# Group-norm and a summed 1x1 convolution in two layers: layer 0's weights ahead of x, an eight-step statistics chain, another job order, shorter warm-ups

## The edit

Layer 0's weights and bias are issued on ScalarE's DMA queue as its first instructions, and no longer on SyncE's queue behind x[1]; layer 1's go behind x[3] (before: x[2]). VectorE sums layer 0's taps ahead of the square of x[0] (before: behind its low part). The chain has 8 steps on VectorE (before 11): the mean is no longer copied, its square is taken by ScalarE, the inverse variance is written once, and intermediate results lie in SBUF. The warm-ups are 6, 0 and 2 matmuls (before 14 and 14), the statistics matmul of chain 0 comes ahead of the channel sums of job 0. ORDER, BATCHES (11 again), the slot tables and SPREAD are new. Layer 1's weights are turned in job 1's turn (before job 2's).

```diff
...
-ORDER = "00001001001100100111000011111111"
-BATCHES = (((0, 1), ()), ((2,), ()), ((3,), ()), ((4,), (0, 1)), ((5, 6), ()),
-           ((7,), (2, 3)), ((8, 9), (4,)), ((10, 11), (5, 6, 7)), ((12, 13, 14, 15), ()), ((), (8, 9, 10, 11)),
-           ((), (12, 13, 14, 15)))
-HI0_SLOTS = (-1, -1, 0, 0, 2, 3, 3, 4, 4, 6, 6, 9, 12, 14, 14, 16)
-SQUARE0_SLOTS = (-1, -1, -1, 0, 1, 2, 3, 5, 7, 8, 10, 11, 12, 13, 15, 16)
-SQUARE1_SLOTS = (1, 2, 3, 5, 6, 8, 9, 11, 17, 19, 19, 20, 23, 24, 24, 25)
-HI1_ON_ACT = (14,)
+ORDER = '00000011001100110011100110011111'
+BATCHES = (((0,), ()), ((1,), ()), ((2, 3), ()), ((4, 5), (0, 1)), ((6, 7), (2, 3)), ((8, 9), (4, 5)), ((10, 11), (6, 7)), ((12, 13), (8, 9)), ((14, 15), (10, 11)), ((), (12, 13)), ((), (14, 15)))
+HI0_SLOTS = (-1, -1, -1, 0, 0, 1, 4, 5, 8, 9, 13, 13, 15, 17, 18, 19)
+SQUARE0_SLOTS = (-1, -1, 0, 0, 1, 1, 3, 4, 6, 6, 10, 12, 14, 17, 18, 20)
+SQUARE1_SLOTS = (2, 2, 3, 5, 7, 9, 11, 12, 14, 16, 21, 21, 25, 25, 27, 28)
+HI1_ON_ACT = (15,)
 HI1_AHEAD = 2
...
 S_RING = 2
-SPREAD = (0.5, 0.75)
-W0_AFTER, W1_AFTER = 1, 2
-WARM_UP = (14, 14)
-W1_SLOT = 2
+SPREAD = (0.6, 0.95)
+W1_AFTER = 3
+EARLY = 2
+WARM_UP = (6, 0, 2)
+W1_SLOT = 1
+SUM1_SLOT = 0
 S_BANKS = 3
...
-STEPS = ("mean", "squared mean", "variance", "guarded variance", "inverse", "mean W 1", "kept inverse", "bias of s",
-         "correction", "std", "beta")
+STEPS = ("variance", "guarded variance", "inverse", "bias of s", "mean W 1", "correction", "std", "beta")
 WINDOW = 7
...
             start, gaps = GAPS * (fed + 1), GAPS * (first - fed - 1)
-            assert n == 0 or fed < first - 1
+            assert n == 0 or fed < first - 1, (n, fed, first)
             share = SPREAD[gaps > GAPS] * gaps / len(STEPS)
...
         self.columns = columns
...
+        self.mean_squares = {p: [n for n, chain in enumerate(self.chains) if n > 0 and chain[0] + 1 == p]
+                             for p in range(len(self.jobs))}
         self.roots = {(p, i): [] for p in range(len(self.jobs)) for i in range(2)}
...
             if n > 0:
...
-        mean = sb("mean", [C, plan.columns])
         squared_mean = sb("squared_mean", [C, plan.columns])
...
         var = sb("var", [C, plan.columns])
...
-        names = ("var", "inverse", "correction", "std")
-        chain_ps = stat_ps[:, 64:64 + len(names) * 16].rearrange("p (i k) -> p i k", k=16)
+        correction = sb("correction", [C, plan.columns])
+        std = sb("std", [C, plan.columns])
+        raw_var = sb("raw_var", [C, plan.columns])
...
         w_loaded = [sem(f"w_loaded{l}") for l in range(LAYERS)]
...
         step_done = sem("step_done")
+        mean_squared = sem("mean_squared")
         root_ready = sem("root_ready")
...
         def wait(e, s, value):
...
-            def load_w(l, w, b):
-                sp.dma_start(w_in[:, l], w.rearrange("(o k) c -> o (k c)", k=TAPS)).then_inc(w_loaded[l], 16)
-                sp.dma_start(b_in[:, l], b.rearrange("(o k) -> o k", k=TAPS)).then_inc(w_loaded[l], 16)
             for g in range(GROUPS):
                 sp.dma_start(x_sb[:, g], x[g]).then_inc(x_loaded[g], 16)
-                if g == W0_AFTER:
-                    load_w(0, w0, b0)
                 if g == W1_AFTER:
-                    load_w(1, w1, b1)
+                    sp.dma_start(w_in[:, 1], w1.rearrange("(o k) c -> o (k c)", k=TAPS)).then_inc(w_loaded[1], 16)
+                    sp.dma_start(b_in[:, 1], b1.rearrange("(o k) -> o k", k=TAPS)).then_inc(w_loaded[1], 16)
...
                 sp.wait_ge(added, UNITS * (slot[1, g] + 1))
...
+            def square_mean(n):
+                of, at = span(n)
+                act.wait_ge(stat_ready, n + 1)
+                nc.scalar.activation(squared_mean[:, of], stat_ps[:, at], ACT.Square).then_inc(mean_squared, 1)
             def take_root(n):
...
                 wait_step(act, n, "guarded variance")
...
+            act.dma_start(w_in[:, 0], w0.rearrange("(o k) c -> o (k c)", k=TAPS)).then_inc(w_loaded[0], 16)
+            act.dma_start(b_in[:, 0], b0.rearrange("(o k) -> o k", k=TAPS)).then_inc(w_loaded[0], 16)
             nc.scalar.preload_act_table(ACT.Sqrt)
-            for kind, layer, g in plan.act[-1]:
+            early = plan.act[-1]
+            for kind, layer, g in early[:EARLY]:
                 if kind == "hi":
...
             weights_hi(0)
+            for kind, layer, g in early[EARLY:]:
+                if kind == "hi":
+                    split_hi(layer, g)
+                else:
+                    square(layer, g)
+            square_mean(0)
             take_root(0)
...
                 if p == W1_SLOT:
...
                 scale_sums(p)
+                for n in plan.mean_squares[p]:
+                    square_mean(n)
                 for n in plan.roots[p, 0]:
...
                 for kind, layer, g in plan.act[p]:
...
             warm_up(WARM_UP[0])
-            channel_sums(0)
             pe.wait_ge(ident_ready, 2)
             turn_weights(0)
+            warm_up(WARM_UP[1])
             add_channels(0)
+            warm_up(WARM_UP[2])
+            channel_sums(0)
             for n, chain in enumerate(chains):
...
                     add_channels(n)
-            warm_up(WARM_UP[1])
             for p in range(len(jobs)):
...
                 products(p, 0)
...
                 mean_ps, mean_sq = stat_ps[:, 0:k], stat_ps[:, k:2 * k]
-                ps = {key: chain_ps[:, j, 0:k] for j, key in enumerate(names)}
-                if name == "mean":
-                    dve.wait_ge(stat_ready, n + 1)
-                    op = nc.vector.tensor_copy(mean[:, of], mean_ps)
-                if name == "squared mean":
-                    wait_step(dve, n, "mean")
-                    op = nc.vector.tensor_tensor(squared_mean[:, of], mean_ps, mean[:, of], ALU.mult)
                 if name == "variance":
-                    wait_step(dve, n, "squared mean")
-                    op = nc.vector.tensor_tensor(ps["var"], mean_sq, squared_mean[:, of], ALU.subtract)
+                    dve.wait_ge(mean_squared, n + 1)
+                    op = nc.vector.scalar_tensor_tensor(out=raw_var[:, of], in0=mean_sq, scalar=EPS,
+                                                        in1=squared_mean[:, of], op0=ALU.add, op1=ALU.subtract)
                 if name == "guarded variance":
                     wait_step(dve, n, "variance")
-                    op = nc.vector.tensor_scalar(var[:, of], ps["var"], 0.0, EPS, ALU.max, ALU.add)
+                    op = nc.vector.tensor_scalar(var[:, of], raw_var[:, of], EPS, None, ALU.max)
                 if name == "inverse":
                     wait_step(dve, n, "guarded variance")
-                    op = nc.vector.reciprocal(ps["inverse"], var[:, of])
+                    op = nc.vector.reciprocal(inv_var[:, of], var[:, of])
+                if name == "bias of s":
+                    wait_step(dve, n, "inverse")
+                    op = nc.vector.scalar_tensor_tensor(out=s_bias[:, of], in0=inv_var[:, of], scalar=-float(C),
+                                                        in1=mean_ps, op0=ALU.mult, op1=ALU.mult)
                 if name == "mean W 1":
...
                             op = nc.vector.tensor_scalar(mean_w[:, to], stat_ps[:, part], w_row[:, l:l + 1], None, ALU.mult)
-                if name == "kept inverse":
-                    wait_step(dve, n, "inverse")
-                    op = nc.vector.tensor_copy(inv_var[:, of], ps["inverse"])
-                if name == "bias of s":
-                    wait_step(dve, n, "inverse")
-                    op = nc.vector.scalar_tensor_tensor(out=s_bias[:, of], in0=ps["inverse"], scalar=-float(C),
-                                                        in1=mean[:, of], op0=ALU.mult, op1=ALU.mult)
                 if name == "correction":
-                    wait_step(dve, n, "inverse")
                     dve.wait_ge(root_ready, 2 * (n + 1))
-                    op = nc.vector.scalar_tensor_tensor(out=ps["correction"], in0=ps["inverse"], scalar=-0.5,
+                    op = nc.vector.scalar_tensor_tensor(out=correction[:, of], in0=inv_var[:, of], scalar=-0.5,
                                                         in1=squared_root[:, of], op0=ALU.mult, op1=ALU.mult)
...
                     wait_step(dve, n, "correction")
-                    op = nc.vector.scalar_tensor_tensor(out=ps["std"], in0=ps["correction"], scalar=1.5,
+                    op = nc.vector.scalar_tensor_tensor(out=std[:, of], in0=correction[:, of], scalar=1.5,
                                                         in1=root[:, of], op0=ALU.add, op1=ALU.mult)
...
                     wait_step(dve, n, "std")
...
                             op = nc.vector.scalar_tensor_tensor(
-                                out=beta[:, to], in0=chain_ps[:, names.index("std"), part],
-                                scalar=b_sum[:, l:l + 1], in1=mean_w[:, to], op0=ALU.mult, op1=ALU.subtract)
```

(7 more changed lines are left out.)

## The program it belongs to

```python
def _L0_conv_ref(x, offsets, tumor_center, kernel_w, kernel_b):
    # x: (4, 128, 192, 192); kernel_w: (128 * 7, 128)
    kern = jnp.einsum('bchw,fc->bfhw', x, kernel_w) + kernel_b[None, :, None, None]
    kern = kern.reshape(B, O, K, H, W)
    return jnp.einsum('bchw,bokhw->bohw', x, kern)

def _gn(v, G=32, eps=1e-5):        # groups lie along the last axis (W): 6 columns each
    B_, H_, W_, C_ = v.shape
    g = v.reshape(B_, H_, W_, G, C_ // G)
    m = jnp.mean(g, axis=(1, 2, 4), keepdims=True)
    s = jnp.var(g, axis=(1, 2, 4), keepdims=True)
    return ((g - m) / jnp.sqrt(s + eps)).reshape(v.shape)

x = x + _L0_conv_ref(_gn(x), ..., L0_conv_kernel_w, L0_conv_kernel_b)
x = x + _L1_conv_ref(_gn(x), ..., L1_conv_kernel_w, L1_conv_kernel_b)
```

## Baseline

| what | value |
|---|---|
| time, median of 3 | 142.63 us (142.19 to 144.15) |
| profiled execution: span on the page | 139.2 us (cores 133.5 to 139.5) |
| busy: VectorE, TensorE, ScalarE, GpSimd | 117.2, 116.6, 102.1, 100.2 us |
| chain that ended last, largest shares | VectorE 55%, TensorE 22% |
| granted TensorE clock, mean of each die | 0.931 and 0.940 |
| idle of VectorE ahead of its multiply (L526) | 8.3 us, 7.7 of it on TensorE's products (L412) |
| HBM | 10.36 MB read, 9.44 MB written |

### One profiled run, no edit

The page is one execution under the profiler, slowest core; times in us unless marked ns, Lnnn a source line. Parts: engine busy times, 40 slices in busy tenths (PEclk is TensorE's granted clock), DMA queues, the critical chain, the costliest instruction groups (busy, mean ns, idle before and its releaser), DMA issues.

```text
span 139.2 us, 2222 instructions; the slowest of 8 cores (133.5 to 139.5 us)
## 1 busy us (share of the span) xinstructions
PE 116.6 (84%) x672; PEld 107.3 (77%) x672; DVE 117.2 (84%) x301; ACT 102.1 (73%) x153; POOL 100.2 (72%) x53
## 2 busy tenths in 40 slices
PE   5953999379979797998998899889998889979850
PEld 4733799389978796987987889888987789877740
DVE  1256939975699759999999999999999999999992
ACT  3255969899689997998998979779447973564400
POOL 2006073799777949798799999799999679999000
PEclk9995599955599959999999999999999999999996
DMA  3999999999300400310340040044400005345454
GB/s 99 224 296 284 311 342 350 330 318 314 119 0 0 169 0 0 134 40 0 145 196 0 0 170 4 2 169 177 169 0 0 2 16 202 144 173 218 203 216 188
DMA packets 5339, 19.93 MB, mean 143 GB/s; under 512 B 848, under 2 KB 848, under 8 KB 5328
## 3 DMA queue, kind: packets, MB, share of 16 engines
q1 hardware_dynamic: 5328, 19.80, 40.5%
HBM read 10.36 MB, written 9.44 MB: 142 GB/s over the span
## 4 chain that ended last, share of the span: by engine, by line
DVE 55%; PE 22%; issue 10%; DMA 6%; POOL 3%; SPq 1%; DVEq 0%; POOLq 0%
DVE z_ps L526 30%; DVE x_sb L534 17%; PE z_ps L412 9%; DMA b_in<-b 6%; PE s_ps L400 5%; PE z_ps L419 4%; PE stat_ps L382 2%; POOL x_lo L351 2%; DVE w_sum L445 1%; DVE mean_w L485 1%; DVE stat_ps L479 1%; POOL x_hi L340 1%; DVE squared_mean L470 1%; DVE beta L508 1%; PE stat_ps L384 1%
## 5 line engine op out<-in xcount | busy, mean ns | idle before, releaser
L351 POOL TENSOR_TENSOR x_lo<-x_sb,x_hi 128x1152 fp32r<-128x1152 f32 x31 | 82.7, 2676 | 21.8 <-ACT x_hi L267 13.2
L526 DVE SCALAR_TENSOR_TENSOR z_ps<-z_ps,beta,s_sb 128x576 f32<-128x576 f32 x64 | 52.3, 818 | 8.3 <-PE z_ps L412 7.7
L298 ACT ACTIVATE s_sb<-s_ps,s_bias,inv_var 128x1152 f32<-128x1152 f32 x32 | 41.8, 1307 | 18.6 <-PE s_ps L400 9.9
L534 DVE TENSOR_TENSOR x_sb<-z_ps,x_sb 128x576 f32<-128x576 f32 x64 | 48.2, 754 | 1.1
L412 PE MATMUL z_ps<-x_hi,wt_hi 128*128 128x288 f32 x128 | 30.8, 323 | 8.5 <-DVE x_sb L534 8.4
L281 ACT ACTIVATE act_junk<-x_sb 128x1152 bf16<-128x1152 f32 x31 | 35.7, 1153 | 1.5 <-DMA x_sb<-x 1.5
L412 PEld LDWEIGHTS z_ps<-x_hi,wt_hi 128*128 128x128 f32 x128 | 22.1, 197 | 13.4 <-issue 13.1
L412 PE MATMUL z_ps<-x_hi,wt_lo 128*128 128x288 f32 x128 | 28.0, 301 | 0.0
L412 PE MATMUL z_ps<-x_lo,wt_hi 128*128 128x288 f32 x128 | 28.0, 301 | 0.0
L400 PE MATMUL s_ps<-x_hi,ones 128*128 128x384 f32 x96 | 23.8, 359 | 2.2 <-DVE x_lo L544 1.2
L400 PE MATMUL s_ps<-x_lo,ones 128*128 128x384 f32 x96 | 23.4, 354 | 0.0
(11 more groups left out here) (46 smaller groups left out, 63.4 us busy)
## 6 DMA issues: line engine op xcount, KB each, us to landing
x_sb<-x SPq DMA_DIRECT2D x16, 576.0 KB, 16.4
out<-x_sb SPq DMA_DIRECT2D x15, 576.0 KB, 2.9
w_in<-w SPq DMA_DIRECT2D x2, 448.0 KB, 8.1
out<-x_sb SPq DMA_DIRECT2D x2, 288.0 KB, 2.1
b_in<-b SPq DMA_DIRECT2D x2, 3.5 KB, 9.6
```

Source lines behind the costliest of these rows:

```text
L298: nc.scalar.activation(s_sb[:, p % S_RING].rearrange("p (k n) -> p k n", k=S_BANKS), s_ps[:, :, 0:S_COLS], ACT.Identity, scale=inv_var[:, ...
L351: nc.gpsimd.tensor_tensor(x_lo[:, p % LO_RING], x_sb[:, g], hi_of(layer, g).bitcast(F32), ALU.subtract).then_inc(lo_ready, 1)
L526: nc.vector.scalar_tensor_tensor(out=z, in0=z, scalar=beta[:, column:column + 1], in1=unit_of(s_sb[:, p % S_RING], a), op0=ALU.add, op1=AL ...
L534: nc.vector.tensor_tensor(xs, z, xs, ALU.add).then_inc(added, 1)
```

## A guess before measuring

VectorE was taken to bound the kernel, busy for 117 of 139 us. From 142.6 us, 2.5 for the opening and 2.7 for the chain were subtracted, giving about 137.5 us, range 134 to 141.

## Measured

Slower: a run takes 26.6% more time than it did.

The kernel after takes 179.49 us (median of 4, 178.81 to 181.87), the kernel before 142.41 us beside it (141.48 to 144.15). The ratio is 1.266, with a 95% interval of 1.258 to 1.273: slower by a quarter, where 137.5 us was forecast. Later on the kernel before was timed again, more often, beside the other kernels: 141.4 us (median of 16) and 141.5 us (median of 13).

A forecast was written before the change was run, and what follows sets the result against it.

The forecast's parts named there:

- The chain: VectorE's statistics: three steps of about 0.15 us fewer in each of 11 chains, 3 us freed, 0.3 given back.
- The opening: Kernel start: weights and x[0] both there near 7 us, first multiply near 16.6 us, 3.3 earlier.
- The earlier first multiply: VectorE's first multiply 3.3 us earlier, ScalarE's own start gaining about 2 us; counted as 2.5 us.
- The new order: Job order: ScalarE's high parts and squares spread out further after six layer-0 jobs, TensorE fed more evenly; counted as nothing.
- The way to a slower end: Opening jobs: few warm-ups keep TensorE's clock low, VectorE stalls 5 to 6 us more; 143.5 to 146 us; slower: 0.08.

## Looking back

### Why the prediction was wrong

The main cause of the outcome: the change moved the results between the statistics steps from PSUM to SBUF, and VectorE is then held at those steps until GpSimd's running instruction is over. With the PSUM tiles put back into the kernel after, and its order, slots, opening and warm-ups left alone, it took 142.4 us instead of 179.5. The old kernel with only the tile of these results moved into SBUF took 180.1 us, where the old kernel itself, timed beside it, took 141.4. With GpSimd's low parts cut to 8 of 1152 columns the kernel after took 140.8 us, its SBUF tiles unchanged. All three edits point to the same pair: where VectorE's inputs lie, and GpSimd's work.

This agrees with the Trainium skill, "SBUF — State Buffer", section "Who interferes with whom": VectorE and GpSimd share a pair of SBUF ports, a VectorE instruction with two SBUF inputs contends with a GpSimd instruction that reads SBUF, and the second to issue is fully blocked; copies and `tensor_scalar` can be in a mode that takes both ports. The traces agree instruction by instruction. In the kernel after each of the 19 small steps longer than 0.3 us on the slowest core began after a GpSimd instruction and ended within 0.03 us of that instruction's end. `std`, `correction` and `beta` (two SBUF inputs) and the guard (`tensor_scalar`, SBUF to SBUF) were held, while the bias of s with one input in PSUM stayed at 0.15 us and a guard that read PSUM at 0.16. `beta` writes SBUF either way and took 0.21 us with `std` in PSUM and 0.56 with `std` in SBUF, so it is the inputs that count.

Point by point:

- The chain, forecast as three instructions fewer on VectorE and about 2.7 us gained. This is the step that failed and made the outcome. It counted instructions and took each one's duration from the old trace, without asking where the inputs of the remaining ones lie. The diff shows `correction`, `std` and `raw_var` becoming SBUF tiles. The term was not -2.7 us but +26.9 us on VectorE (std, beta, guard and correction with 981, 559, 729 and 678 ns a step instead of 163, 210, 160 and 158), and another 10.4 us of waiting for products, together 37.3 us, where the spans of the kernel after and of the same kernel with PSUM tiles differ by 37.1. Without the SBUF tiles the term was badly sized too: the short chain alone, in PSUM, left the old kernel at 141.85 us against 141.53 beside it. It saved only two instructions a chain (a second reciprocal replaced the copy), and VectorE waited 2.3 us for ScalarE's roots (before 0.6) and 1.3 us for the squared mean.
- The opening, forecast with weights and x[0] both there near 7 us and the first multiply at 16.6 us instead of 19.9. Wrong. The forecast took the tap sum's wait for one for the weights, but the row of the old trace names the bias, and it came last in both kernels. The weights landed at 8.5 us and x[0] at 8.3 us, 1.6 us later than before; the bias, issued 0.9 us earlier on another queue, landed at 11.27 us, and the tap sum began where it began before. With the sum in front, the square and the low part of x[0] moved behind it, and the square (1.36 us alone) was itself held behind GpSimd for a total of 2.94 us. The first multiply started at 21.79 us, 1.9 us later than before and not 3.3 earlier.
- The earlier first multiply, counted as 2.5 us at the end. It didn't come about, so its worth isn't shown, and it is doubtful: in the new order with PSUM tiles, first multiplies at 21.27 and 25.23 us (the latter with the old loads and 14 and 14 warm-ups) ended in 142.4 and 142.7 us.
- The new order, counted as nothing. With PSUM tiles order, opening and chain together gave 1.007 of the old time (1.004 to 1.011), where the forecast for the three was 5 us less. The short chain alone gave 1.004, and old or new loads and warm-ups made 0.3 us, so the order by itself is worth little either way, an estimate from these three. With PSUM tiles GpSimd lost 11.6 us at the start behind layer 1's weights, where it had lost 1.0, and was then full for whole stretches of 15 us. Whether this eats what a better order could bring is not shown: the run that moved those weights two jobs later moved the idle time with them, had VectorE's low part of x[0] held (3.77 us instead of 1.35), and took 146.05 us.
- The way to a slower end, named as TensorE's lower clock in the opening jobs behind few warm-ups, 143.5 to 146 us. It wasn't what happened. With PSUM tiles the few warm-ups took 142.4 us and the 14 and 14 took 142.7. The granted clock did fall, to 0.67 between 65 and 80 us on the slowest core, but as a consequence of the held steps: with PSUM tiles and the same few warm-ups it was 1.00 in that stretch. And it is no main term: at the same mean clock over the span a core of the kernel after took 172.0 us (0.916) and one of the kernel before 139.5 us (0.918).

What stays open: what the new order would take if GpSimd weren't kept waiting at the start.

### What to carry to other kernels

When GpSimd works on SBUF nearly all the time, keep at least one input of VectorE's small instructions in PSUM where that is possible: an instruction of one column took 2.39 us instead of 0.22. Before pricing a diff that moves intermediates, list for each VectorE instruction the memory of every input, and look at what GpSimd does meanwhile; an instruction's duration in the old trace holds only for its old places. In these traces a held instruction was counted as busy time and no wait was listed; it showed by a mean several times its usual duration, and by ends that coincided with those of GpSimd's instructions. Where a row names what ended a wait, plan with that one: here the 3.5 KB bias, and not the 448 KB of weights. And a VectorE instruction with two SBUF inputs that is moved to another time, as the square of x[0] was, can meet a GpSimd instruction there.

### What the runs showed of the hardware that was not expected

- An instruction of one column is held as well: a `beta` of 128x1 took 2.39 us, about 2.2 us of it behind a low part of 2.6 us.
- A reciprocal from SBUF to SBUF was not held in any of its 11 turns, some of them beside a running low part (163 ns mean in the run that moved the old kernel's tile into SBUF, where copies had 457 and guards 1206 ns).
- GpSimd's one-input `tensor_scalar` (1.16 us) held VectorE's steps as well as its two-input subtraction did (2.66 us): a guard at 59.79 us took 1.02 us, until the high part begun at 59.63 ended. GpSimd's own durations stayed the same there (2661 ns a low part, before 2676). But it can be held too: in the run with layer 1's weights turned later, a low part that met VectorE's square took 3.44 us instead of 2.6.
- A bias of 3.5 KB issued at 1.17 us landed at 11.27 us (10.1 us), later than the 448 KB of weights issued ahead of it on the same queue (7.8 us), while x was loading on the other queue.
